# Four weight fetches put on another DMA queue, one Q fetch five steps later, two PSUM copies given to another engine

### Which function is being tuned?

```python
def attn(x):                      # x: (32, 2048, 1024), 16 heads of 64
    Q, K, V = heads(x@Wq.T+bq), heads(x@Wk.T+bk), heads(x@Wv.T+bv)
    Qf, Kf = (relu(einsum('bhnd,fd->bhnf', t / 64**0.25, P)) + 1e-6 for t in (Q, K))
    KV, Ksum = einsum('bhnf,bhnd->bhfd', Kf, V), Kf.sum(axis=2)
    den = einsum('bhnf,bhf->bhn', Qf, Ksum) + 1e-6
    return merge(einsum('bhnf,bhfd->bhnd', Qf, KV) / den[..., None]) @ Wo.T + bo
def ffn(x):                       # ff = 4096; fix rounds to multiples of 2**-8
    h = fix(pwl_gelu(fix(x @ w1 + b1)))   # 33-point table, linear between the points
    return fix(h @ w2 + b2)
x = x + layernorm(attn(layernorm(x)))
x = x + layernorm(ffn(layernorm(x)))
```

### What does the change do?

W1's four parked pieces are issued from ACT's list, after the ReLU of Q tiles 48, 52, 56 and 58, in place of SP's list. The transposing fetch of Q block 1 moves from step NT+9 to NT+14 of SP's list. For the last sequence the K sums (two 128x512 copies) and the transposed KV (one 128x1024 copy) are copied out of PSUM by ACT in place of DVE; what each waits for is kept.

```diff
--- before.py
+++ after.py
@@ -521,8 +521,7 @@
                     v.wait_ge(sem("prod"), 16 * s)
                     v.wait_ge(sem("dsum"), 16 * s)
                 for hf in range(2):
-                    v.tensor_copy(out=ksbc[:, hf * 512:hf * 512 + 512],
-                                  in_=bk[(2 if s < BCORE - 1 else 4) + hf])._wait_ge(
+                    v.tensor_copy(out=ksbc[:, hf * 512:hf * 512 + 512], in_=bk[2 + hf])._wait_ge(
                         sem("ksmm"), 2 * s + hf + 1).then_inc(sem("kso"), 1)
 
             def ksum_eps(s):
@@ -733,8 +732,6 @@
                     ksum_eps(s)
                 if t == NT + 2:
                     kv_mask(s)
-                if t == NT + 4:
-                    kv_t_out(s)
                 if t == NT + 7:
                     x2_add(0, 0)
                 if t == NT + 8:
@@ -747,8 +744,6 @@
                     q_den(t - 18)
                 if t == NT:
                     ksum_diag(s)
-                if t == NT + 1:
-                    ksum_out(s)
                 if 1 < t < NT:
                     k_add(t, 0)
                 if t >= 18:
@@ -863,6 +858,16 @@
                     a.activation(out=q_feat(r)[:, hf * 512:hf * 512 + 512], in_=bk[q_banks(r)[hf]],
                                  func=AF.Relu)._wait_ge(sem("qmm"), 2 * r + hf + 1).then_inc(sem("qe"), 1)
 
+            def load_w1(i):
+
+                if i == 0:
+                    a.wait_ge(sem("gw1s"), 256)
+                if i == 3:
+                    a.wait_ge(sem("dsum"), NT - 8)
+                a.wait_ge(sem("qmm"), 2 * min(48 + 4 * i, 58) + 2)
+                a.dma_start(out=w1[:, i * FF:i * FF + FF],
+                            in_=w1scr[:, i * FF:i * FF + FF]).then_inc(sem("w1l"), 16)
+
             def kv_out(s):
                 if s:
                     a.wait_ge(sem("mk"), s)
@@ -870,6 +875,19 @@
                     a.copy(out=kvs[:, 3 * i:3 * i + n, :],
                            in_=bk[5 + i][:, 0:129 * n].rearrange("p (c j) -> p c j", j=129))._wait_ge(
                         sem("kvmm"), 16 * s + 16).then_inc(sem("kve"), 1)
+
+            def ksum_out_last():
+                s = BCORE - 1
+                a.wait_ge(sem("prod"), 16 * s)
+                a.wait_ge(sem("qc"), 2 * s)
+                for hf in range(2):
+                    a.copy(out=ksbc[:, hf * 512:hf * 512 + 512], in_=bk[4 + hf])._wait_ge(
+                        sem("ksmm"), 2 * s + hf + 1).then_inc(sem("kso"), 1)
+
+            def kv_t_out_last():
+                s = BCORE - 1
+                a.wait_ge(sem("mmm"), 16 * s)
+                a.copy(out=kvT, in_=psT)._wait_ge(sem("kvtmm"), s + 1).then_inc(sem("kvT"), 1)
 
             def m_out(s, c):
                 n = 8 * s + c
@@ -1028,6 +1046,10 @@
                     kv_out(s)
                 if t >= NT:
                     q_seed(t - 16)
+                if t == NT + 1:
+                    ksum_out_last()
+                if t == NT + 4:
+                    kv_t_out_last()
                 if t == NT + 6:
                     o_square(0, 0)
                 if t == NT + 9:
@@ -1036,6 +1058,8 @@
                     x2_square(0, 1)
                 if t >= 17:
                     q_out(t - 17)
+                if t - 17 in (48, 52, 56, 58):
+                    load_w1((48, 52, 56, 58).index(t - 17))
                 if 0 <= s < BCORE - 1 and u == 0:
                     kv_out(s)
                 if s >= 0 and 5 <= u < 13:
@@ -1326,15 +1350,6 @@
                     load_q(0)
                     for m in range(2):
                         load_x2(m)
-                if t in (NT + 2, NT + 6, NT + 10, NT + 11):
-                    i = (NT + 2, NT + 6, NT + 10, NT + 11).index(t)
-                    if i == 0:
-                        y.wait_ge(sem("gw1s"), 256)
-                    y.wait_ge(sem("qmm"), 2 * (48 + 4 * i if i < 3 else 58) + 2)
-                    if i == 3:
-                        y.wait_ge(sem("dsum"), NT - 8)
-                    y.dma_start(out=w1[:, i * FF:i * FF + FF],
-                                in_=w1scr[:, i * FF:i * FF + FF]).then_inc(sem("w1l"), 16)
                 if t >= 18:
                     q_store(t - 18)
                 if s >= 0 and 5 <= u < 13:
@@ -1349,7 +1364,7 @@
                     y.wait_ge(sem("xa"), s2 + 1)
                     y.dma_start_transpose(out=xnF[0][:, :, s2 * 128:s2 * 128 + 128],
                                           in_=xn2).then_inc(sem(f"t{s2}"), 16)
-                if t == NT + 9:
+                if t == NT + 14:
                     load_q(1)
                 if t == NT + 13:
                     y.wait_ge(sem("mmm"), 64)
```

### What does the profiler show before the change?

How to read it: one execution, slowest core, us unless ns; L and a number is a source line. 1 busy time by engine, 2 the same in 40 slices (tenths; PEclk the granted TensorE clock), 3 DMA queues, 4 the chain that set the end, 5 groups by cost and what they waited for, 6 DMA issues and landing times.

```text
span 2785.8 us, 50132 instructions; the slowest of 8 cores (2775.2 to 2785.8 us)
## 1 busy us (share of the span) xinstructions
PE 2740.9 (98%) x17224; PEld 1661.8 (60%) x17224; DVE 2148.3 (77%) x2706; ACT 1898.3 (68%) x3095; POOL 501.0 (18%) x1101
## 2 busy tenths in 40 slices
PE   7999999999899999999999999999999999999998
PEld 4544444444366666666666666666666666666665
DVE  6767787776987787777887787778887787778877
ACT  2223333333678888878888888888888888888876
POOL 1122121120211112212111112211111112211111
PEclk8999999999999999999999999999999999999999
DMA  8667666565756566676666666566666665656664
GB/s 229 164 128 144 143 132 150 122 142 114 210 158 182 183 182 175 183 202 183 196 197 197 182 182 198 183 182 185 193 199 194 200 194 176 183 176 191 188 186 151
DMA packets 326615, 491.55 MB, mean 176 GB/s; under 512 B 208480, under 2 KB 208608, under 8 KB 325856
## 3 DMA queue, kind: packets, MB, share of 16 engines
q1 hardware_dynamic: 316064, 469.47, 58.3%
q0 software_dynamic: 10304, 18.88, 4.5%
HBM read 400.19 MB, written 71.30 MB: 169 GB/s over the span
## 4 chain that ended last, share of the span: by engine, by line
PE 91%; DVE 3%; DMA 2%; SPq 1%; issue 1%; ACT 1%; POOL 0%; ACTq 0%; DVEq 0%; POOLq 0%
PE bk L376 30%; PE bk L394 30%; PE bk L356 8%; PE bk L259 8%; PE bk L280 8%; PE bk L291 6%; PE bk L308 1%; DMA w2r<-w2scr 1%; SPq L1244 1%; DMA wkf<-wk_n 1%; DVE prod L544 0%; PE bk L343 0%; DMA mscr<-mst 0%; DVE den L555 0%; DMA xr<-xin 0%
## 5 line engine op out<-in xcount | busy, mean ns | idle before, releaser
L376 PE MATMUL bk<-xnF,w 128*128 128x256 bf16 x8192 | 936.1, 273 | 3.2 <-DMA xnF<-xn 1.8
L394 PE MATMUL bk<-w2r,yb 128*128 128x512 bf16 x4096 | 925.9, 379 | 2.2 <-DMA w2r<-w2scr 1.9
L376 PEld LDWEIGHTS bk<-xnF,w 128*128 128x128 bf16 x8192 | 801.3, 98 | 151.2 <-issue 5.1
L976 ACT ACTIVATE kbuf<-bk,b1s 128x256 int32<-128x256 f32 x1024 | 425.1, 470 | 352.5 <-PE bk L376 352.4
L394 PEld LDWEIGHTS bk<-w2r,yb 128*128 128x128 bf16 x4096 | 400.4, 98 | 439.1 <-issue 4.3
L639 DVE TENSOR_TENSOR y1b<-y1b,y0b 128x1024 f32<-128x1024 f32 x256 | 312.8, 1222 | 244.6 <-ACT y1b L995 240.6
L644 DVE TENSOR_TENSOR jbi<-jbi,y1b 128x1024 f32<-128x1024 int32 x256 | 313.6, 1225 | 8.7
L648 DVE SCALAR_TENSOR_TENSOR jbi<-jbi,y0b 128x1024 f32<-128x1024 f32 x256 | 313.2, 1223 | 6.6
L987 ACT ACTIVATE segb<-kbuf,cst 128x1024 int32<-128x1024 int32 x256 | 294.8, 1151 | 7.3
L995 ACT ACTIVATE y1b<-segb,cst 128x1024 f32<-128x1024 int32 x256 | 290.7, 1136 | 1.1 <-DVE jbi L644 1.1
L993 ACT ACTIVATE y0b<-segb 128x1024 f32<-128x1024 int32 x256 | 269.7, 1053 | 4.1
(11 more groups left out here) (108 smaller groups left out, 2359.7 us busy)
## 6 DMA issues: line engine op xcount, KB each, us to landing
w2r<-w2scr SPq DMA_DIRECT2D x512, 512.0 KB, 5.0
xr<-xin SPq DMA_DIRECT2D x128, 512.0 KB, 7.8
yout<-rr SPq DMA_DIRECT2D x63, 512.0 KB, 3.3
qscr<-qn SPq DMA_DIRECT2D x64, 256.0 KB, 6.3
w2scr<-w_d POOLq DMA_DIRECT2D x32, 256.0 KB, 6.6
mscr<-mst SPq DMA_DIRECT2D x32, 256.0 KB, 6.2
msb<-mscr SPq DMA_DIRECT2D x16, 512.0 KB, 7.9
wkf<-wk_n SPq DMA_DIRECT2D x4, 1024.0 KB, 13.3
```

The costliest lines, as they stand in the source:

```text
L376: ins = pe.matmul(HB[a][:, sub * 256:sub * 256 + 256], lhsT=w1[:, d * FF + fc * 128:d * FF + fc * 128 + 128], rhs=xnF[j % 2][:, d, :], sta ...
L394: ins = pe.matmul(ACC[n], lhsT=yb[q % 3][:, f * 256 + s2 * 128:f * 256 + s2 * 128 + 128], rhs=w2r[pr % 6][:, (f % 2) * D + hf * 512:(f % 2 ...
L976: ins = a.activation(out=kbuf[g % 2][:, o:o + 256], in_=HB[h][:, sub * 256:sub * 256 + 256], func=AF.Identity, scale=256.0, bias=b1s[:, fc ...
```

### How fast was the old version?

| what | value |
|---|---|
| three runs | 2783.67, 2787.61, 3114.45 us (median 2787.61) |
| profiled execution | 2787.31 us; span of its slowest core 2785.8 us |
| spans of the 8 cores | 2775.2 to 2785.8 us; granted clock 0.994 to 0.996 |
| PE busy | 2740.9 us (98%) |
| DVE, ACT, POOL busy | 2148.3 (77%), 1898.3 (68%), 501.0 us (18%) |
| chain that ended last | PE 91%, DVE 3%, DMA 2%, SPq 1%, issue 1%, ACT 1% |
| stretch of 240 us, 560 to 800 us | PE busy 230.13 us |
| 700 to 720 us, 20 us | PE 16.91, DVE 19.52, ACT 9.02 us |
| 720 to 740 us, 20 us | PE 20.00, DVE 18.36, ACT 14.96 us |
| 740 to 767 us, 27 us | PE 22.23, DVE 23.81, ACT 17.45 us; granted clock 0.87, DMA engines 0.90 busy |

### What did the forecast say?

The prediction took TensorE to bound the kernel almost everywhere. Returns of 1.6 us at the first stall and 5.5 us at the second summed to 7 us, giving 2780 us, range 2774 to 2788.

### What happened to the run time?

New time over old: 0.9983, so close to no change.

| | before | after |
|---|---|---|
| median of 21 runs | 2786.52 us | 2782.09 us |
| ratio of the two | 1 | 0.9983, 95% interval 0.9975 to 0.9990 |
| spans of the 8 cores, profiled execution | 2775.2 to 2785.8 us | 2770.4 to 2786.5 us |
| mean of these spans | 2780.2 us | 2774.9 us |

The account below looks back on a forecast made before the run.

Parts of the forecast that it names:

- PE loses only some 10 us here: Windows from 560 to 800 us: PE busy 230.1 of 240 us, so reordering can return about 10 us plus a slower clock.
- The first stall: 2.34 us before Q tile 52, ACT's seed waiting for a buffer DVE frees; moving copies to ACT returns 1.3 to 2 us.
- The second stall: 4.55 us before Q tile 61 plus 2.57 us of lower clock; an earlier KV-Wo store returns 4 to 7 of 7.1 us.
- The losing side: W1 on a second queue still fills the DMA engines, delays stores and transposes; late Q fetch holds block 1: 5 us lost, 2793 us.
- The lower clock goes with the idle time: Q tile 61's 16 matmuls take 6.18 us against 3.61, 2.57 us lost to the lower clock right after idle time.
- PE carries it to the end: The 7 us gained before the first W1 matmul last to the kernel's end, unless that matmul's transposed input becomes the new wait.
- The transposed input of W1: At the first W1 matmul, its transposed input might become the new wait; DVE's earlier chain makes that milder; no size given.

### Why was the prediction right in its time and wrong in one of its causes?

The prediction was 2780 us in 2774 to 2788, and 2782.09 us were measured, 4.4 us below before where 7 us were counted. The range also held the time before, 2786.52 us, so that landing in it says little. In part it was luck: one return was counted too small, another too large, and a loss behind the stretch not at all.

Three measures are used. The mean span is the mean time of cores 2 to 7 over the runs of a kernel. The stretch runs from Q tile 47 to a W1 matmul some 20 us after the first one, 93.4 us before, in the mean of the eight cores of one profiled execution. A stall is idle time of PE ahead of a Q tile.

**The main cause.** The gain comes mainly from two of the three edits, both in the 75 us between the last K and V tile and the first W1 matmul: the copies given to ACT and the Q fetch issued later. With these two together, and W1 left on SP's queue, the mean span fell by 3.8 us (2778.2 to 2774.4); the whole change brought 4.7 us (to 2773.5). With the two copies alone on ACT it fell by 1.9 us (to 2776.3), with the Q fetch alone later by 1.4 us (to 2776.8), with W1 alone on ACT's queue by 0.1 us (to 2778.1). These sum to 3.4 us; that the whole brought 1.3 us more is at the edge of the scatter. Undoing the Q fetch costs 1.7 us, undoing W1 0.9 us, the latter within the scatter.

**PE loses only some 10 us here, so that bounds the gain: right.** The bound was read from 230.1 busy us of the 240 from 560 to 800 us. The whole change shortened the stretch by 6.1 us, and the time moved by no more.

**The first stall, 1.3 to 2 us back from DVE's copies: right in mechanism, too small in size.** The prediction counted on 1.97 us of copies leaving a DVE busy for 19.52 of 20 us and took a part of the 2.34 us stall before Q tile 52 as return. The stall went altogether, and the part of the stretch up to the first matmul of the attention output, 25.6 to 26.2 us before, took 23.3 us in every core: 2.6 us less in the mean. On four of the eight cores the stall had also brought the lower clock, 5.2 to 5.3 us for the 16 matmuls after it in place of 3.61 us, of which 0.5 to 0.6 us remained as time.

**The second stall, 4 to 7 us back because W1 leaves SP's queue and the Q fetch moves: the step that failed.** The rest of the stretch became 3.5 us shorter, where 5.5 us were counted. The count took the slowest core's stall of 4.55 us ahead of Q tile 61; over the eight cores it was 2.0 to 4.6 us, 3.6 in the mean. And it lumped two edits and rested on W1 standing ahead of the store of the KV-Wo matrix on the same queue. Moved alone, W1 halved ACT's wait for those stores (6.9 to 3.4 us) and the stall (to 1.9 us), and still gained nothing in the mean span: on four of the eight cores the transposing fetch of Q block 1, now beside W1, landed 10.5 to 11.0 us after its issue (before, 4.9 to 8.7 us on all), and DVE waited up to 4.7 us for Q stores. The fetch moved alone, with W1 left in place, cut the stall to 0.7 us, the wait of ACT to 3.9 us and that of DVE from 1.6 to 0.1 us. With the fetch late and the copies moved, the stall was 1.0 us with W1 on ACT's queue, 0.5 us with W1 on SP's at its old steps and 0 with three of its pieces there a step earlier, and the stretch did not need W1's move (87.3, 86.1 and 86.9 us). With the copies and W1 moved and the fetch early, the stall was 2.7 us. So the moment of the fetch decides about this stall, not W1's queue.

Why the early fetch costs so much is not settled. It runs on the DMA engines, which were 0.90 busy in the 27 us from 740 us on before and 0.73 after, and its issue alone holds SP's list for 3.47 us on the slowest core before, where a W1 piece takes 0.51 us and a store 0.32 us; no run parts the two. The Trainium skill, "DMA: Bandwidth & Descriptors", section "Queues, rings and completion order", says that SP and ACT each own a ring on the same 16 DMA engines, and that an engine takes turns between the rings by packets. No run here shows the turns. W1 landed sooner from ACT's queue (7.7 us in place of 10.2 us on one core), but also from SP's once the fetch was late (7.2 to 9.0 us on the eight cores).

**The losing side, W1 on a second queue delaying stores and transposes: it showed with W1 moved alone**, on four cores, as told above. With the fetch late as well, DVE's wait for Q stores was 1.0 us in the mean, 1.6 before.

**The lower clock goes with the idle time: right in the main.** The 16 matmuls of Q tile 61 took 6.18 us after 4.55 us of idle time, and 4.90 to 6.40 us on seven of the eight cores; on the eighth they kept 3.61 us after 2.71 us. After the change all eight cores ran them at 3.61 us, after waits of 0 to 2.0 us.

**PE carries it to the end: partly.** Of the 6.1 us the mean span kept 4.7 us. PE still stands 0.8 to 4.0 us ahead of a KV-Wo product; on the slowest core ACT comes late there because it waits 3.23 us for DVE, which is busy 25.77 of 27 us. PE also waits for block 1's x rows, about 1.0 us in the mean with and without the change, but 1.7 us with the Q fetch alone late and 1.9 to 2.1 us where the copies were moved too and W1 stayed on SP's queue. So W1's move may pay there; the runs do not settle it, since its 0.9 us lie within the scatter. The transposed input of W1, named as a possible new wait, cost nothing at the first W1 matmul. It cost 7.7 us later in the feed-forward stage on one core of the profiled execution, 0.3 to 1.7 us on the others (0.2 to 2.3 us before), so the slowest core shows less of the gain than the mean.

**Not tried:** W1 and the Q fetch without the copies; the fetch's issue taken off SP's list without a change of its moment; and block 1's x rows ahead of W2 on SP's queue.

### What carries over to other kernels?

When a store lands late behind several transfers, test the moment of each before giving one another queue. Here the Q fetch was issued 44 us ahead of its first use; issued five steps later, with nothing else changed, it took the stall ahead of Q tile 61 from 3.6 to 0.7 us, and with the copies moved as well W1's queue made no difference that the runs could tell. Where several edits meet one stall, price each from its own wait rows on all cores, and ask what the relieved engine waits for next; W1's move alone halved ACT's wait (6.9 to 3.4 us), and on half the cores DVE then waited 1.3 to 4.7 us for its stores. On eight cores compare the mean span and the length of the stretch beside the slowest core's time, which one core's unlucky waits can cover.

### What did the runs show of the hardware that was not expected?

A wait of the same 2.33 to 2.34 us before the same 16 matmuls was followed by 3.61 us in four cores of the kernel before (granted clock 1.00 from 709.4 to 717 us) and by 5.18 to 5.30 us in the other four (0.78): whether the clock falls to the lower of its two levels is not told by the length of the wait alone. With 1 MB fetches issued from another queue beside it, a transposing fetch of 512 KB landed 10.5 to 11.0 us after its issue on four of eight cores and 4.7 to 5.7 us after it on the other four. Its issue held SP's list for 2.2 to 5.3 us there; issuing a 1 MB fetch cost ACT 0.34 us.
